# A macaron network of six residual stages: gate/up of all expert tiles in one sweep, the exactness sums on another engine, row tiles handed over one by one

## The diff under test

- Gate/up of all eight expert tiles runs as one sweep over four PSUM banks; then come turning, down and mixing, by pairs of tiles. The mixing products of row tile 0 all come ahead of the last ones of row tile 1. Gelu, mix, hidden and expert output work on two tiles at once; `gate_up` holds all eight tiles and is laid over the dispatch tiles.
- The expert weights come in eight transfers of gate/up weights and then two of down weights, issued once the tokens have landed.
- The exactness sums are of the low 16 bits of the FFN weights, on ScalarE instead of VectorE: three in linear attention, three in m1 ahead of its exponentials, two between its gelus.
- Division, residual and norm go row tile by row tile into linear attention and into f0; linear attention makes its products and features by row tile.
- The flag is read ahead of f0, outside the branch; tokens are turned ahead of the branch; the exact network's branch comes first. The scaling of the last FFN weights on GpSimd moves from linear attention to f0.

```diff
+GATE_BANK = (4, 6, 7, 5)
+HID_BANK = (0, 1)
+DOWN_BANK = (2, 3)
+MIX_BANK = (4, 6)
+INEXACT_BANK = 7
...
-CHECKS = (2, 3, 5, 6)
-LEAD = 4
+LA_TURN = (0, 7)
+LA_KEYS = (1, 2)
+LA_QUERIES = (3, 5)
+TURN_BANK = {"m0": (4, 5), "m1": (4, 5), "f0": (7, 5), "fa": (6, 7), "f1": (6, 7)}
 
...
+            sp.wait_ge(sem("ld_first"), 16)
             for t in range(ST):
-                sp.dma_start(wx[:, t, :], ins["wx"][t]).then_inc(sem(f"ld_pair{t}"), 16)
+                sp.dma_start(w_gate[:, t, :], ins["w_gate"][t]).then_inc(sem(f"ld_gate{t}"), 16)
+            for h in range(2):
+                sp.dma_start(w_down[:, h * SH:h * SH + SH, :].rearrange("p t c -> p (t c)"), ins["w_down"][h]).then_inc(sem(f"ld_down{h}"), 16)
             sp.dma_start(late[:], ins["late"]).then_inc(sem("ld_late"), 16)
             sp.dma_start(ffw[:], ins["ffw"]).then_inc(sem("ld_ffw"), 16)
             view = out.rearrange("(t p) d -> p t d", p=P)
...
                 def gate_and_up(t):
 
-
-                    pe.wait_ge(*reached(f"{st}_slots_t", BANKS_L if t == 1 else t // 2 + 1))
-                    if t >= 2:
-                        pe.wait_ge(*reached(f"{st}_biased", t - 1))
+                    pe.wait_ge(*reached(f"{st}_slots_t", min(t + 1, BANKS_L)))
+                    if t >= len(GATE_BANK):
+                        pe.wait_ge(*reached(f"{st}_biased", t - len(GATE_BANK) + 1))
                     if st == "m0":
-                        pe.wait_ge(sem(f"ld_pair{t}"), 16)
+                        pe.wait_ge(sem(f"ld_gate{t}"), 16)
                     for e in range(2):
-                        mm = pe.matmul(ps[e * SLOTS:e * SLOTS + SLOTS, 4 + t % 2, :], slots_t[:, t * P + e * SLOTS:t * P + e * SLOTS + SLOTS],
-                                       wx[:, t, e * EW:e * EW + 2 * FE], start=True, stop=True)
+                        mm = pe.matmul(ps[e * SLOTS:e * SLOTS + SLOTS, GATE_BANK[t % len(GATE_BANK)], :],
+                                       slots_t[:, t * P + e * SLOTS:t * P + e * SLOTS + SLOTS], w_gate[:, t, e * GW:e * GW + GW], start=True, stop=True)
                     mm.then_inc(sem(f"{st}_gate_up"), 1)
 
...
+                def combine(i, p):
+
+                    pe.wait_ge(*reached(f"{st}_eout", p + 1))
+                    if p == 0:
+                        pe.wait_ge(*reached(f"{st}_biased", len(GATE_BANK) + 1 + i))
                         if st == "m0":
                             pe.wait_ge(sem("twos"), 1)
-                    for i in range(PER):
-                        mm = pe.matmul(ps[:, 6 + i, 0:D + 1], comb[:, t, half(i)], eout[:, t, 0:D + 1], start=t == 0, stop=t == ST - 1)
+                    for t in (2 * p, 2 * p + 1):
+                        mm = pe.matmul(ps[:, MIX_BANK[i], 0:D + 1], comb[:, t, half(i)], eout[:, t, 0:D + 1], start=t == 0, stop=t == ST - 1)
+                    if p == BANKS_L - 1:
+                        mm.then_inc(sem(f"{st}_combined"), 1)
+
+                for t in range(ST):
                     gate_and_up(t)
-                for t in range(ST):
-                    turn_hidden(t)
-                    if t + LEAD < ST:
-                        gate_and_up(t + LEAD)
-                    if t >= 1:
-                        down(t - 1)
-                    if t >= 2:
-                        combine(t - 2)
-                down(ST - 1)
-                combine(ST - 2)
+                turn_hidden(0)
+                turn_hidden(1)
+                down(0)
+                down(1)
+                turn_hidden(2)
+                combine(0, 0)
+                turn_hidden(3)
+                combine(0, 1)
+                down(2)
+                down(3)
                 if st == "m1":
+                    pe.wait_ge(*reached(f"{st}_biased", ST))
                     pe.wait_ge(sem("inexact_max"), 1)
-                    turn(ps[0:1, 0, 0:P], inexact_max[:, 0:1]).then_inc(sem("inexact_turned"), 1)
-                combine(ST - 1)
-                keep_clock(2, WARM[st])
+                    turn(ps[0:1, INEXACT_BANK, 0:P], inexact_max[:, 0:1]).then_inc(sem("inexact_turned"), 1)
+                combine(0, 2)
+                combine(0, 3)
+                for p in range(BANKS_L - 1):
+                    combine(1, p)
+                combine(1, BANKS_L - 1)
+                if st == "m0":
...
+                for i in range(PER):
+
+                    pe.wait_ge(*reached(f"{st}_z", i + 1))
+                    turn(ps[:, LA_TURN[i], 0:P], z[st][:, i, :]).then_inc(sem(f"{st}_zturned"), 1)
+                    pe.wait_ge(sem(f"{st}_zt"), i + 1)
+                    if i == 0:
+                        pe.wait_ge(sem("ld_late"), 16)
+                    pe.matmul(ps[:, LA_KEYS[i], 0:P], la_zt[:, half(i)], wqkv[:, D:2 * D], start=True, stop=True).then_inc(sem(f"{st}_keys"), 1)
+                    pe.matmul(ps[:, LA_QUERIES[i], 0:P], wqkv[:, 0:D], la_zt[:, half(i)], start=True, stop=True).then_inc(sem(f"{st}_queries"), 1)
+                    pe.matmul(ps[:, LA_TURN[i], 0:P], la_zt[:, half(i)], wqkv[:, 2 * D:3 * D], start=True, stop=True).then_inc(sem(f"{st}_values"), 1)
+                keep_clock(4, WARM["la_features"])
                 pe.wait_ge(sem("la_ones"), 1)
...
-                    turn_tokens(st, (6, 7))
...
-                if st == "f0":
-                    pe.wait_ge(sem("inexact"), 1)
-                    pe.wait_ge(sem("ffw_hi"), 16)
-                any_low = pe.value_load(inexact[:], min_val=0, max_val=1)
+                turn_tokens(st, TURN_BANK[st])
+                with pe.If(any_low == 0):
+                    network(True)
                 with pe.If(any_low != 0):
                     network(False)
-                with pe.If(any_low == 0):
-                    network(True)
                 if st == "f0":
                     pe.wait_ge(sem("w3_scaled"), 1)
...
+            for st in ("m0", "la", "m1"):
+                {"m": moe_tensor, "l": linear_attention_tensor}[st[0]](st)
+            pe.wait_ge(sem("inexact"), 1)
+            pe.wait_ge(sem("ffw_hi"), 16)
+            any_low = pe.value_load(inexact[:], min_val=0, max_val=1)
+            keep_clock(2, WARM["m1"])
+            ffn_tensor("f0", any_low)
+            favor_tensor("fa")
+            ffn_tensor("f1", any_low)
...
                     tokens_out(0)
+                    for u in range(3, 6):
+                        low_half_sum(u)
...
+                def gelu(p):
+                    act.wait_ge(*reached(f"{st}_biased", 2 * p + 2))
+                    gates = gate_up[:, 2 * p:2 * p + 2, 0:FE]
+                    act.activation(gates, gates, ACT.Gelu).then_inc(sem(f"{st}_gelu"), 1)
+
+                def hidden_out(p):
+                    act.wait_ge(*reached(f"{st}_hturned", p + 1))
+                    act.copy(hmid_t[:, p, :], ps[:, HID_BANK[p % 2], :]).then_inc(sem(f"{st}_hmid_t"), 1)
 
...
                 gelu(0)
-                for t in range(ST):
-                    if t + 1 < ST:
-                        gelu(t + 1)
-                    act.wait_ge(*reached(f"{st}_hturned", t + 1))
-                    if t >= 2:
-                        act.wait_ge(*reached(f"{st}_down", t - 1))
-                    act.copy(hmid_t[:, t % 2, :], ps[:, t % 2, 0:FE]).then_inc(sem(f"{st}_hmid_t"), 1)
+                if st == "m1":
+                    low_half_sum(6)
+                gelu(1)
+                if st == "m1":
+                    low_half_sum(7)
+                gelu(2)
+                hidden_out(0)
+                hidden_out(1)
+                gelu(3)
+                hidden_out(2)
+                hidden_out(3)
                 if st == "m1":
                     act.preload_act_table(ACT.Silu)
                 else:
                     act.preload_act_table(ACT.Exp)
...
+            def low_half_sum(u):
+
+                if u == 0:
+                    act.wait_ge(sem("ld_ffw"), 16)
+                else:
+                    act.wait_ge(sem("inexact_sum"), u)
+                act.activation(differs[:], low_halves[:, u * LOW:u * LOW + LOW, 0], ACT.Identity, accum_out=inexact_sum[:, u:u + 1])\
+                    .then_inc(sem("inexact_sum"), 1)
+
...
+                for i in range(PER):
+                    rows_out(i)
+                    powers(i)
+                for u in range(3):
+                    low_half_sum(u)
...
-            def inexact_weights(u):
-
-                if u == 0:
-                    dve.wait_ge(sem("ld_ffw"), 16)
-                    dve.wait_ge(sem("ffw_hi"), 16)
-                else:
-                    dve.wait_ge(sem("inexact_sum"), u)
-                part = slice(u * LOW, u * LOW + LOW)
-                dve.scalar_tensor_tensor(differs[:], ffw[:, part], 1.0, as32(ffw_hi[:, part]), ALU.mult, ALU.not_equal,
-                                         accum_out=inexact_sum[:, u:u + 1]).then_inc(sem("inexact_sum"), 1)
 
...
+                for t in range(3):
                     biased(t)
+                mix(0)
...
```

(155 more changed lines are left out.)

268 lines of the change are left out of this document (152 added, 116 removed).

## The program it belongs to

```python
# x: 8 x 256 x 128; x is the same array through all six residual stages
x = x + 0.5 * moe(layernorm(x))                 # "m0": 16 experts x 64 slots
x = x + linear_attention(layernorm(x))          # "la"
x = x + 0.5 * moe(layernorm(x))                 # "m1": the weights of m0
x = x + 0.5 * ffn(layernorm(x))                 # "f0": ternary weights
x = x + favor_attention(layernorm(x))           # "fa"
x = x + 0.5 * ffn(layernorm(x))                 # "f1": the weights of f0

def moe(x):
    x = affine_layernorm(x); se = affine_layernorm(slot_embeds) * scale
    logits = einsum('bnd,esd->bnes', x, se)
    dispatch = softmax(logits, over tokens); combine = softmax(logits, over experts and slots)
    slots = einsum('bnd,bnes->besd', x, dispatch)
    gate = gelu(einsum('besd,edf->besf', slots, Wg) + bg)   # D = 128, F = 256
    up = einsum('besd,edf->besf', slots, Wu) + bu
    eout = einsum('besf,efo->beso', gate * up, Wd) + bd
    return einsum('bns,bso->bno', combine, eout)

def ffn(x):   # widths 128 -> 512 -> 512 -> 512 -> 128
    h = silu(tlin(x, w1)) * tlin(x, w2)
    return tlin(gelu(tlin(gelu(tlin(h, h1)), h2)), w3)      # tlin: product, then a scale per output
```

## Where the time went without the edit

| what | value |
|---|---|
| time, median of 3 runs | 142.21 us (141.84 to 142.57) |
| span of the profiled execution, slowest core | 140.6 us (cores: 137.7 to 140.6) |
| TensorE (PE) busy | 125.9 us, 90% |
| VectorE (DVE) / ScalarE (ACT) / GpSimd (POOL) busy | 84.4 / 69.3 / 16.2 us |
| chain that ended last, by engine | PE 65%, DVE 16%, ACT 7%, DMA 4%, POOL 4%, issue 3% |
| gate/up products, L427 | 64, 609 ns each |
| one exactness sum on DVE, 128x640, L917 | 0.82 us and 0.08 us to read the sum, x8 |
| ACT on 128x256 / 128x512 | 0.37 to 0.48 / 0.60 us; reading a sum 0.24 us |
| bytes moved by DMA | 16.8 MB, at 290 to 350 GB/s from 7 to 52 us |

### Its profile

One profiled execution on the slowest core, in us unless ns is written; L12 is line 12 of the kernel. 1 busy time (PEld: TensorE's weight loads), 2 busy tenths in 40 slices (PEclk: granted clock), 3 DMA queues, 4 the chain that ended last, 5 costly groups with the idle time before them and its releaser, 6 DMA issues.

```text
span 140.6 us, 2303 instructions; the slowest of 8 cores (137.7 to 140.6 us)
## 1 busy us (share of the span) xinstructions
PE 125.9 (90%) x823; PEld 85.0 (60%) x823; DVE 84.4 (60%) x244; ACT 69.3 (49%) x169; POOL 16.2 (12%) x28
## 2 busy tenths in 40 slices
PE   6937979999999978879999999979999899979993
PEld 2315668823577544368843567738996557548992
DVE  0197169267662646668897798476434687658321
ACT  3026238683345040429594333417866266418960
POOL 0077000000100160350000000030000400030000
PEclk9995599999999999999999999999999999999999
DMA  3999999999999980000000000000000000000001
GB/s 99 251 290 327 349 334 337 337 344 322 379 327 344 350 315 0 0 0 0 0 5 0 0 0 7 0 5 0 5 0 0 0 0 7 0 5 5 0 0 37
DMA packets 2461, 16.80 MB, mean 119 GB/s; under 512 B 272, under 2 KB 784, under 8 KB 1040
## 3 DMA queue, kind: packets, MB, share of 16 engines
q1 hardware_dynamic: 1872, 13.60, 29.6%
q0 software_dynamic: 144, 2.62, 5.3%
q10 hardware_dynamic: 432, 0.40, 1.2%
HBM read 16.49 MB, written 0.13 MB: 118 GB/s over the span
## 4 chain that ended last, share of the span: by engine, by line
PE 65%; DVE 16%; ACT 7%; DMA 4%; POOL 4%; issue 3%; POOLq 0%; DVEq 0%; ACTq 0%
PE ps L540 12%; PE ps L427 10%; PE ps L325 9%; PE ps L463 7%; PE ps L451 6%; PE ps L392 4%; PE ps L368 4%; DMA disp<-in_slot_embeds 4%; ACT disp_t L664 3%; PE ps L585 3%; PE ps L571 2%; ACT silu_out L767 2%; DVE differs L917 2%; POOL rstd_f L267 1%; DVE slot_stat L865 1%
## 5 line engine op out<-in xcount | busy, mean ns | idle before, releaser
L331 PE MATMUL ps<-zeros 128*128 128x512 bf16 x62 | 18.5, 445 | 1.2 <-DVE zeros L922 1.2
L427 PE MATMUL ps<-wx,slots_t 128*64 128x512 f32 x64 | 16.4, 609 | 0.5 <-DVE gate_up L965 0.2
L736 ACT COPY hmid_t<-ps 128x256 f32<-128x256 f32 x16 | 6.0, 373 | 17.3 <-PE ps L325 17.3
L965 DVE SCALAR_TENSOR_TENSOR gate_up<-ps,rz_s,wx 128x512 f32<-128x512 f32 x16 | 11.8, 746 | 3.0 <-PE ps L427 3.0
L540 PE MATMUL ps<-act_hi,ffw_hi 128*128 128x256 f32 x64 | 12.3, 292 | 0.6 <-ACT act_hi L771 0.6
L331 PEld LDWEIGHTS ps<-zeros 128*128 128x128 bf16 x62 | 6.8, 112 | 8.8 <-issue 4.1
L368 PE MATMUL ps<-zt,slot_t 128*128 128x256 f32 x32 | 9.4, 452 | 2.5 <-ACT slot_t L695 1.0
L664 ACT ACTIVATE disp_t<-ps,negmax_s 128x256 f32<-128x256 f32 x16 | 7.4, 478 | 7.6 <-DVE negmax_s L888 7.6
L540 PE MATMUL ps<-act_lo,ffw_hi 128*128 128x256 f32 x64 | 11.1, 280 | 0.0
L463 PE MATMUL ps<-eout,comb 128*128 128x129 f32 x64 | 11.0, 298 | 0.0
L1050 DVE TENSOR_TENSOR act_lo<-act_whole,act_hi 128x256 fp32r<-128x256 f32 x16 | 6.8, 423 | 6.2 <-ACT act_whole L786 5.6
(11 more groups left out here) (175 smaller groups left out, 224.9 us busy)
## 6 DMA issues: line engine op xcount, KB each, us to landing
wx<-in_wx SPq DMA_DIRECT2D x8, 1088.0 KB, 19.4
ffw<-in_ffw SPq DMA_DIRECT2D x1, 2816.0 KB, 42.2
ffw_hi<-in_ffw POOLq DMA_DIRECT2D x1, 2560.0 KB, 15.3
late<-in_late SPq DMA_DIRECT2D x1, 1186.0 KB, 31.1
disp<-in_slot_embeds SPq DMA_DIRECT2D x2, 256.0 KB, 6.0
first<-in_first ACTq DMA_DIRECT2D x1, 194.5 KB, 5.9
norm_rows<-in_norm_rows ACTq DMA_DIRECT2D x1, 128.0 KB, 6.5
out<-first SPq DMA_DIRECT2D x1, 64.0 KB, 1.6
```

Source lines behind the costliest of these rows:

```text
L331: pe.matmul(ps[:, bank, :], zeros[:, 0:P], zeros[:], start=True, stop=True, skip_group_check=True)
L427: mm = pe.matmul(ps[e * SLOTS:e * SLOTS + SLOTS, 4 + t % 2, :], slots_t[:, t * P + e * SLOTS:t * P + e * SLOTS + SLOTS], wx[:, t, e * EW:e ...
L965: dve.scalar_tensor_tensor(gate_up[:, t % LEAD, :], ps[:, 4 + t % 2, :], rz_s[:, t:t + 1], wx[:, t, W_BIAS:W_DOWN], ALU.mult, ALU.add)\
```

## On the chip

The edit cost 1.6% of the run time.

The changed kernel takes 144.16 us (median of 5 runs, 143.32 to 145.25) against 142.21 us before (141.84 to 142.57): the ratio is 1.0158, 95% interval 1.0118 to 1.0197. It is slower, by 1.2 to 2.0%, where 140.1 us was forecast. The profiled execution has a span of 141.7 us on its slowest core, core 0 (core 5 was the slowest before), and the cores lie between 136.9 and 141.7 us.

What follows compares the result with a forecast made beforehand. The prediction took TensorE to bound both mixture stages, with the handovers on the path. Gains 0.5 + 1.5 + 0.5 + 1.6 less losses 1.2 + 0.3 + 0.5 gave 2.1 us, from 142.2 to 140.1 us, range 137.2 to 143.0.

Steps and rivals of the forecast that it cites:

- 1.5 us for the sums in both places: Moved exactness sums: 1.2 us lost in linear attention and 0.3 us ahead of m1's exponentials.
- the sweep is worth nothing: Both mixture stages: sweeping gate/up keeps all matmul work on a busy TensorE, so the sweep itself gains 0.
- the handovers and the earlier slot rows bring 4.1 us: Gains: 1.5 us into linear attention, 0.5 us its features by tile, 1.6 us into the FFN, 0.5 us slot rows.
- 1.6 us stood in the sum: Handover from m1 into the FFN: row tile 0 combined first and the flag read earlier, 1.6 us less.
- the 0.5 us that was put: Start of the kernel: slot rows landing without expert weights beside them, 0.5 us less.
- the FFN weights land near 51.8 us: Weight loading: expert weights start later, so the FFN weights land near 51.8 us, where it was 49.9 us.
- this gives back 1.0 to 1.2 us in linear attention: Linear attention: ScalarE waits for the FFN weights, then does three sums, delaying its copy; loss of 1.0 to 1.2 us.
- set due at 53.7 us: Linear attention: ScalarE's copy of the turned output, at 56.21 us before, would be due at 53.7 us.
- the 54.7 us that was put: Linear attention: ScalarE, after waiting for the FFN weights and three sums of some 0.95 us, is free at 54.7 us.
- three sums ahead of m1's exponentials cost 0.3 us: m1: three more sums, 2.85 us, stand in a gap of 2.57 us before the exponentials; loss of 0.3 us.
- the branch costs 0.5 us over both networks: Both FFNs: the branch's jump now follows turning and network, little of it hidden; loss of 0.5 us over two networks.
- The strongest way to the other side: Late weights stall linear attention by 3 us, each FFN branch exposes over 1 us of fetching: 144 us; slower by over 0.5%: 0.18.

## Review

### Why the prediction was wrong

The forecast was 140.1 us, a gain of 2.1 us; the kernel became 1.95 us slower. Two things made it so, and each was shown by taking it away. The larger is ScalarE's wait for the FFN weights in linear attention, ahead of the exactness sums that the change put there; in the kernel before, the first sum started at 60.6 us, long behind the landing at 49.9 us (core 5). With the same sums reading data that had long landed, the time fell from 144.16 to 139.57 us, and with those three sums left out to 139.68 us. The other is the order of the FFN's two branches, with the skip of the inexact network behind the exact one: with the old order alone put back, the time fell to 141.11 us, and with the old order and the turning inside the branch to 140.9 us. Both taken away, the kernel took 135.46 us, 4.4% under the kernel before. The runs without the wait leave three of the eight parts of the weights out of the exactness test; a kernel that sums them all at a later place was not run.

In the mean of the eight cores the rest of the change won 8.0 us by the end of f0 (3.9 in m0, 0.8 in linear attention, 2.8 in m1, 0.5 in f0), the wait with the fall of the clock behind it cost 5.1 us and the order of the branches 3.4 us. The forecast had 4.1 us of gains, 1.5 us for the sums in both places and 0.5 us for the branches: the sweep, put at nothing, won 6.2 us of this, the other gains came to less than half of what was put, and the two losses to four and seven times their terms.

**That the sweep is worth nothing**, since TensorE was busy 17.07 of 17.2 us and no product is left out: wrong, by 2.6 us in m1 and 3.6 us in m0 in the mean of the cores. From the first gate product to the last mixing product of m1 the kernel before took 71.22 to 90.97 us, 19.75 us (core 5), and the changed one 73.06 to 90.16 us, 17.10 us (core 0); TensorE's busy time within this stretch is 19.48 and 16.92 us on all eight cores. In the old pipeline each tile went from turning to gate/up to down to mixing; the chain of the kernel before, in m1:

```profile
81.30 1.01 PE ps L427 x4
82.31 0.44 PE ps L451 x8
82.75 0.64 PE ps L463 x4
83.39 0.22 PE ps L325 x2
83.61 0.59 PE ps L451 x8
84.19 0.64 PE ps L463 x4
```

Four mixing products took 0.64 us there and 0.45 us in the changed kernel, where 24 in a row took 2.84 us, 0.47 us for four; four gate/up products took 1.01 us and in the sweep 7.02 / 8 = 0.88 us; eight down products 0.44 to 0.59 us and then 1.97 / 4 = 0.49 us. A busy engine was taken for one whose work can't get quicker: the same products took less. They now stand in longer runs of their own kind and shape; the order, the PSUM banks and the work by two tiles changed together, and no run takes them apart, so that the order alone does it is not shown. The row of m1 was also taken for both stages. In m0 of the kernel before, TensorE waited for expert weights on five of the eight cores, 1.0 to 2.6 us, as here on core 0:

```profile
PE ps L427 <- DMA wx<-in_wx: 2.3, 2, 1.2
```

Its stretch from gate/up to mixing took 19.6 us on the three cores without that wait and 21.2 us in the mean; in the changed kernel it took 17.2 us at the least and 17.6 us in the mean. So some 2.5 us of the 3.6 us are quicker products; the rest is less waiting for weights and, on one core, a fall of the clock behind such a wait.

**That the handovers and the earlier slot rows bring 4.1 us**: too large. From the end of the last mixing product to the first silu of f0 it was 4.47 us (90.97 to 95.44 us) and became 3.85 us (90.16 to 94.01 us), a gain of 0.6 us where 1.6 us stood in the sum: the second row tile's division, residual, norm and turning stay on the path whole. Linear attention without its wait takes 9.3 us, 0.8 us less than before. The second half of the slot rows lands at 6.6 us, not 7.2 us, in the mean of the cores: the 0.5 us that was put. Together 1.9 us.

**That the FFN weights land near 51.8 us**: right; the mean of the cores is 51.5 us, the latest 54.3 us.

**That this gives back 1.0 to 1.2 us in linear attention**: this is the term that turned the sign. The direction was right and the size was not: with the wait linear attention takes 13.3 us and without it 9.3 us, so it gives back 4.0 us, and 1.1 us more in m1. This is the step that failed: ScalarE's copy of the output that TensorE has turned, which linear attention's last product reads, was set due at 53.7 us, by subtracting 2.5 us from its start of 56.21 us on core 5. Without the wait it starts at 49.9 us in the mean of the cores. The old start was 54.8 us in that mean, so 1.4 us of the miss are the choice of the slowest core and 2.4 us the gains ahead of it, 4.9 us and not 2.5 us. With the wait it starts at 54.0 us, near the 54.7 us that was put. A landing does not move when the work ahead of it gets quicker. Each us that the sweep won in m0 was one us more of waiting for the same transfer, so a better estimate of the sweep alone would not have moved the end of linear attention, 55.5 us against 56.2 us before.

The 1.1 us fit the fall of TensorE's clock. Right behind the wait of 4.4 us in the changed kernel, from 57 to 60 us, the granted clock is half, 1.2 GHz, and the four products of the features (L542) take 3.31 us, not 1.88 us; without the wait it stays at 2.4 GHz there. On all eight cores these four took 3.2 to 3.6 us behind the wait, and m1 took 14.7 us up to its first gate product, against 13.6 us without the wait; from there to the last mixing product both take 17.2 us. The Trainium skill, page "TensorE: Matmul & The Clock Gate", section "Part 1: The HAM clock gate", says that the clock is gated by how busy the engine has recently been; the trace agrees.

**That three sums ahead of m1's exponentials cost 0.3 us**: no cost is seen. From the end of linear attention to m1's first gate product it is 13.6 us without the stall, with the sums in it, and 13.6 us in the kernel before. m1 as a whole is 31.3 us without the stall, 2.8 us less than before.

**That the branch costs 0.5 us over both networks**: wrong, by a factor of seven, and in f0 alone. On core 6 of the changed kernel, by stretch (us, then PE, PEld, DVE, ACT, POOL busy, clock, DMA):

```profile
101.00:104.00 3.00, 0.24 (x1) 0.27 (x2) 0.00 (x0) 2.11 (x4) 0.00 (x0) 0.80 0.00 0
104.00:108.00 4.00, 4.00 (x18) 3.55 (x19) 0.73 (x3) 0.00 (x0) 0.00 (x0) 0.50 0.01 4
```

TensorE stands still for 2.84 us between the network and the last layer, and the clock is then at half, 1.2 GHz, so the last layer's 16 products take 3.76 us where they took 2.02 us on core 0, whose clock held. The idle time alone is 2.4 to 2.8 us on all cores; with the fall of the clock on four of them f0 loses 3.4 us in the mean, 19.0 against 15.6 us.

What the engine does in these 2.4 us is not shown. On core 0 the profile has one load of instructions on queue q8 between 103.0 and 104.0 us, just ahead of the idle time from 104.0 to 106.5 us:

```profile
q8 instruction: 1, 0.02, 6.1%
```

The Trainium skill, page "Runtime: NRT & Kernel Launch", section "Instruction fetch mechanics", says that a taken branch to code outside the window already loaded forces a fetch before execution goes on; this row would fit it. On all eight cores a load on q8 starts between 0.23 us before and 0.29 us after the end of f0's network, and takes 0.9 to 1.4 us. The same pair of branches in f1 leaves no such gap in the changed kernel (its last layer starts at 137.4 us, right behind the network); there the load starts 2.5 to 2.7 us before the network's end on all eight cores. With the old order the nearest load starts over 4 us before the end of f0's network, and the skip of the same code costs nothing visible. That the order decides in f0 is shown; that the load is what TensorE waits for is only suggested by its time, and why it comes earlier in f1 stays open.

**The strongest way to the other side** was named: weights that land so late that linear attention stalls by 3 us, and over 1 us of fetching at each FFN branch, 144 us. Its time and its two places are nearly what happened, with 4.0 us, and with one branch of the two at 3.4 us. Its reason for the stall is not: the weights landed at 51.5 us in the mean, where 51.8 us was forecast, and the work that had to wait for them came sooner. The gains upstream were put too small to make that wait long, and no row of before could show what a skip costs behind the network.

### What to carry to other kernels

Before work is moved to where it waits for a transfer, compare the landing with the moment the work would be due after all the other gains of the change; if the landing is later, every gain ahead of it is lost, and the clock may fall behind the hole. Take that moment over all cores and not from the slowest one. Look at what stands behind a skip over unused code: in f0 it cost 3.4 us between the work and what reads it and nothing visible ahead of the work, though in f1 neither place cost anything. And do not read a busy share near 100% as a floor: see whether products of the same shape take longer in the mixed order than in a run of their own.

### What the runs showed of the hardware that was not expected

- Four fp32 mixing products of 128x129 took 0.64 us between products of other shapes and 0.47 us in a run of 24; from the first gate/up product of m1 to its last mixing product TensorE's busy time fell from 19.48 to 16.92 us on all eight cores, for the same products.
- A skip over a network's code behind TensorE's last product left it idle for 2.4 to 2.8 us on all eight cores, and ahead of the network for nothing visible. The same order cost nothing in the second FFN.
- Idle times of 2.4 to 2.8 us on TensorE ahead of f0's last layer were followed by half the clock on four of the eight cores and not on the others; those of 2.4 to 5.4 us in linear attention were followed by it on all eight.
- Issuing the weights when the tokens had landed, instead of at the start, moved the FFN weights' landing by 0.8 us in the mean of the cores but by 2.6 us on the latest one (one execution each), since the tokens themselves landed between 3.3 and 5.7 us after their issue.
